# Ternary feed-forward: the bias products cut to 32 rows each, put together on four row groups, and moved directly behind the down projection

## The edit

The tile of b1 goes from 128 x 512 to 128 x 128: chunk f has its two rows at rows 32f and 32f+1, and the rest of its 32 rows is zero. The matmul of a chunk with b1 takes those 32 rows alone, against 32 rows of ones, so that the four of a step lie on the four row groups of the array. They are taken out of the chunks and issued one behind the other, directly behind the down projection, ahead of the wait for xl; at the start of a stage they come first of all. The layout of b1 and of the column that separates its remainder changes with it, and the two tiles of the preparation get 128 columns in place of 512.

```diff
--- before.py
+++ after.py
@@ -79,7 +79,7 @@
         self.wguT, self.wdT = keep("wguT", [P, 2 * FFN]), keep("wdT", [P, 3, C])
         self.w1q = keep("w1q", [P, F_HID], F32R)
         self.w2q = keep("w2q", [P, CHUNKS * C], F32R)
-        self.b1 = keep("b1", [P, F_HID], F32R)
+        self.b1 = keep("b1", [P, P], F32R)
         self.ones_row = keep("ones_row", [P, F_HID], F32R)
         self.ones128, self.windows_of = keep("ones128", [P, P], F32R), keep("windows_of", [P, P], F32R)
         self.biases = keep("biases", [P, sum(BIASES.values()) * C], F32R)
@@ -182,7 +182,7 @@
         q_chain = Chain(sem("q_chain"), 6)
         q_src = fp4.rearrange("p (b i) -> p b i", i=BLK)
 
-        b1_high = sb("b1_high", [P, F_HID], F32R)
+        b1_high = sb("b1_high", [P, P], F32R)
         total, scale, tern = sb("total", [P, 2]), sb("scale", [P, 2]), sb("tern", [P, 2, F_HID])
         totalled, summed = sem("totalled"), sem("summed")
         t_chain = Chain(sem("t_chain"), 5)
@@ -1665,12 +1665,16 @@
                         last = pe.transpose(xT[:, (2 * u + half) * P:(2 * u + half + 1) * P], xn[:, u, half, :], ident)
                 last.then_inc(xT_ps, 1)
 
+            def biases(k):
+                wait_done(pe, hl_ok, k * CHUNKS)
+                for f in range(CHUNKS):
+                    rows = slice(32 * f, 32 * f + 32)
+                    pe.matmul(hidden[f], core.b1[rows, :], core.ones_row[rows, :], start=True, stop=False)
+
             def up(k, chunks):
                 pe.wait_ge(xl_ok, done(k + 1))
                 for f in chunks:
                     w1 = core.w1q[:, f * P:(f + 1) * P]
-                    wait_done(pe, hl_ok, (k - 1) * CHUNKS + f + 1)
-                    pe.matmul(hidden[f], core.b1[:, f * P:(f + 1) * P], core.ones_row[:, :], start=True, stop=False)
                     pe.matmul(hidden[f], w1, xr[:, :], start=False, stop=False)
                     pe.matmul(hidden[f], w1, xl[:, :], start=False, stop=True).then_inc(h_ps, 1)
 
@@ -1693,6 +1697,7 @@
             def step(k, first, left):
                 down(k)
                 if left:
+                    biases(k + 1)
                     up(k + 1, range(2))
                 turn_y(k)
                 if left:
@@ -1700,6 +1705,7 @@
                 if left > 1:
                     turn_x(k + 2)
 
+            biases(0)
             turn_x(0)
             up(0, range(CHUNKS))
             turn_x(1)
@@ -2141,8 +2147,9 @@
     put("h_b_out", np.tile(h("b_out")[None, :], (P, 2)))
     put("W1T", i["L1_ffn_W1"].T)
     put("W2T", i["L1_ffn_W2"].T.reshape(CHUNKS, P, C).transpose(1, 0, 2).reshape(P, CHUNKS * C))
-    put("b1", np.tile(i["L1_ffn_b1"][None, :], (2, 1)))
-    put("minus_low", np.array([[0.0], [-1.0]]))
+    first, second = (np.arange(P) % 32 == n for n in range(2))
+    put("b1", np.where((first | second)[:, None], i["L1_ffn_b1"].reshape(CHUNKS, P).repeat(32, 0), 0.0))
+    put("minus_low", np.where(second, -1.0, 0.0)[:, None])
     put("b2", i["L1_ffn_b2"][:, None])
     put("wqT", i["L1_attn_b_wq"].reshape(C, 8, G_DIM).transpose(2, 1, 0).reshape(P, 8 * C))
     put("wk_upT", i["L1_attn_b_wk_up"].T)
```

## The computation

```python
x = x + _L1_ffn_ref(_layernorm(x, axis=-1), L1_ffn_W1, L1_ffn_b1, L1_ffn_W2, L1_ffn_b2)

def _L1_ffn_ref(x, W1, b1, W2, b2):
    def _quantize(W):
        gamma = jnp.mean(jnp.abs(W))
        return jnp.clip(jnp.round(W / (gamma + EPS)), -1.0, 1.0)
    Wq1 = _quantize(W1)          # 512 x 128
    Wq2 = _quantize(W2)          # 128 x 512
    h = jax.nn.relu(jnp.einsum('bsd,fd->bsf', x, Wq1) + b1)
    out = jnp.einsum('bsf,df->bsd', h, Wq2) + b2
    return out
```

## The kernel as it stood

| what | value |
|---|---|
| time, median of 3 runs | 2043.16 us (2039.17 to 2044.4) |
| the profiled execution's own time | 2044.69 us |
| its span in the profile | 2042.9 us |
| PE busy, share of the span | 1700.0 us, 83% |
| VectorE (DVE) busy | 1442.8 us, 71% |
| ScalarE (ACT) busy | 1077.0 us, 53% |
| first and last start of the matmul with b1 (L1673) | 1423.3 and 2035.0 us, 128 of them |
| granted clock of TensorE, 1940 to 2036 us | 0.98 of full speed |
| the same, 1440 to 1470 us | 1.00 of full speed |

### Its profile

The page is one execution under the profiler, slowest core; times in us unless marked ns, Lnnn a source line. Parts: engine busy times, 40 slices in busy tenths (PEclk is TensorE's granted clock), DMA queues, the critical chain, the costliest instruction groups (busy, mean ns, idle before and its releaser), DMA issues. The chain is left out here.

```text
span 2042.9 us, 42744 instructions
## 1 busy us (share of the span) xinstructions
PE 1700.0 (83%) x16625; PEld 1141.1 (56%) x16625; DVE 1442.8 (71%) x2996; ACT 1077.0 (53%) x1863; POOL 255.6 (13%) x375
## 2 busy tenths in 40 slices
PE   4899997677776888757777699997979999999698
PEld 2344443455553656535555465546756777777476
DVE  7455454799994788859999533456773888888666
ACT  1688887556654322136656200124863555555487
POOL 2000000000001332300000011450000222222100
PEclk9999999799997999969999799997996999999899
DMA  5000000000000000001111300590000000000011
GB/s 209 2 2 2 2 2 1 0 0 1 1 1 1 1 1 1 1 0 34 39 31 32 103 0 0 186 383 20 0 0 1 3 3 3 3 3 3 1 36 46
DMA packets 60224, 59.30 MB, mean 29 GB/s; under 512 B 1936, under 2 KB 59536, under 8 KB 59664
## 3 DMA queue, kind: packets, MB, share of 16 engines
q1 hardware_dynamic: 60048, 56.82, 8.2%
HBM read 48.03 MB, written 8.78 MB: 28 GB/s over the span
## 5 line engine op out<-in xcount | busy, mean ns | idle before, releaser
L634 ACT ACTIVATE spike_w<-banks 128x1024 f32<-128x1024 f32 x256 | 244.6, 1025 | 45.3 <-PE banks L669 44.2
L1857 ACT ACTIVATE gqa_pr<-banks 128x768 f32<-128x768 f32 x128 | 104.0, 813 | 82.1 <-PE banks L1988 82.1
L1005 PE MATMUL banks<-wguT,fp_xqT 128*128 128x352 f32 x256 | 124.3, 574 | 25.9 <-ACT fp_xqT L944 22.0
L683 PE MATMUL banks<-spike_w,spike_vp 128*32 128x256 f32 x2048 | 137.9, 387 | 3.1 <-ACT spike_w L634 1.4
L1405 PE MATMUL banks<-taps_w,hyena_xnT 128*128 128x384 f32 x384 | 131.4, 493 | 0.0
L1596 DVE SCALAR_TENSOR_TENSOR ternary_hl<-banks,ternary_hr 128x512 fp32r<-128x512 f32 x128 | 86.1, 691 | 63.0 <-ACT ternary_hr L1635 62.9
L1764 POOL TENSOR_TENSOR gqa_pr<-gqa_pr 128x256 f32<-128x256 f32 x128 | 92.7, 725 | 298.5 <-ACT gqa_pr L1857 298.5
L151 DVE BATCH_NORM_STATS2 st<-x 128x6 f32<-128x128 f32 (+1 forms) x512 | 109.6, 279 | 18.7 <-DMA x<-scratch 11.0
L1791 DVE RECIPROCAL gqa_total<-gqa_total 128x128 f32<-128x128 f32 x128 | 119.9, 941 | 1.5 <-ACT gqa_total L1863 1.5
L1006 PE MATMUL banks<-wguT,fp_xqT 128*128 128x352 f32 x256 | 111.5, 521 | 0.0
L1776 DVE TENSOR_REDUCE gqa_nmx<-banks 128x2 f32<-128x256 f32 x128 | 52.2, 408 | 82.8 <-PE banks L1977 82.8
(11 more groups left out here) (264 smaller groups left out, 4339.5 us busy)
## 6 DMA issues: line engine op xcount, KB each, us to landing
hyena_toep<-filters SPq DMA_DIRECT2D x64, 512.0 KB, 7.9
x<-in_x SPq DMA_DIRECT2D x4, 1024.0 KB, 14.6
scratch<-x SPq DMA_DIRECT2D x16, 256.0 KB, 2.1
x<-scratch SPq DMA_DIRECT2D x16, 256.0 KB, 2.7
out<-x SPq DMA_DIRECT2D x16, 256.0 KB, 2.3
raw_weights<-in_wr SPq DMA_DIRECT2D x1, 2400.0 KB, 17.4
weights<-in_wf SPq DMA_DIRECT2D x1, 1351.5 KB, 7.7
raw_weights<-in_wr SPq DMA_DIRECT2D x1, 1187.5 KB, 12.6
```

What stands on the lines that cost most here:

```text
L634: act.activation(w[:, u % RING, 2 * half:2 * half + 2, :, :].rearrange("p g m n -> p (g m n)"), banks_of(u, half).rearrange("p a n -> p (a ...
L683: last = pe.matmul(outs[32 * g:32 * g + 32, :], vp[:, s % 2, mh, UNITS * g + j, :], w[:, u % RING, g, mh, :], start=(j == 0 and mh == 0), ...
L1005: pe.matmul(gate[:, half, :], xT_half, core.wguT[:, 0:FFN], start=True, stop=True)
L1857: act.activation(pr[:, n % 2, u, :, 0:ROW], Y2, ACT.Exp).then_inc(expd, 1)
```

## A guess before measuring

The prediction took a loop through TensorE, ScalarE and VectorE as the bound of the 6.10 us ternary step. About 30 steps at 0.68 us gave 20 us, stage starts 1.8 us: sum 22 us, so 2021 us, range 2014 to 2030.

## Timing with the edit

New time over old: 0.9889, so faster.

The kernel takes 2018.82 us (median of 4 runs, 2017.6 to 2020.84) in place of 2041.16 us for the kernel before (4 runs, the same and one beside the changed kernel). The ratio is 0.9889, with a 95% interval of 0.9877 to 0.99: faster by 22.3 us.

What follows compares the result with a forecast made beforehand.

Steps and rivals of the forecast that it cites:

- Three products with b1 out of the front half of the loop: Ternary stages, xl to ScalarE's second evictions, 2.83 us: products of chunks 0, 1, 2 leave, 0.23 us each, saving 0.69 us.
- The back half of the loop: Ternary step, from ScalarE's second pair through last two hl, addition and next xl to TensorE's release: taken as 3.28 us.
- the prediction had 0.68: Gain per ternary step: from 6.10 us to 5.42 us, with a little allowed for hand-overs.
- ScalarE as the next bound: Ternary step: ScalarE idles only 0.24 and 0.53 us ahead of evictions, so it allows no less than 5.33 us.
- Four products on four row groups: Before the up projection: start within 0.03 us, cost about 0.3 us together, and fit where TensorE waits for xl.
- The clock does not fall: Ternary stages: feared fall of TensorE's granted clock, 1.0 to 0.5, would give about 2110 us; 0.03 for slower.
- The starts of the stages: Starts of both ternary stages: four products fewer between xl and the last chunk, 4 x 0.23 us each, 1.8 us.
- 30 steps with the full gain: Both ternary stages: 0.68 us gained over about 30 full steps, 20 us.

## Review

### Why the prediction was right, and where its sizes were off

The prediction said 2021 us with a range of 2014 to 2030; 2018.82 us were measured, against 2041.16 before.

**The main cause.** A step of the two ternary stages was a loop: xl releases TensorE, TensorE fills the hidden chunks, ScalarE and VectorE take them, VectorE adds to x and makes the next xl. The products with b1 stood inside that loop, between xl and the chunks, though they need no xl. Taken out, they run while VectorE still makes xl, and the step falls from 6.10 to 5.31 us; the two stages together fall by 23.3 us in the traces. That they cost nothing in these steps is shown by the kernel that has none of them: 5.31 us a step as well. What is left of the loop is 0.78 us from the up projection to the first eviction, 0.71 us to the first hl, 2.48 us of the four hl to the addition, 0.60 us to xl and 0.74 us to the next up projection. The place does most of it: moved with all 128 rows, they bring the step to 5.50 us and the kernel to 2022.3 us. The four row groups bring the last 0.2 us a step, since four full products (1.16 us from the last down product to the up projection) reach past xl, and four side by side (0.76 us at the least) do not.

**Three products with b1 out of the front half of the loop, from xl to ScalarE's second pair of evictions, 0.69 us: right.** It was 2.83 us and is 2.14 us.

**The back half of the loop, from that pair to the next up projection, held at 3.28 us: off by 0.11 us.** It is 3.17 us (from 1962.59 to 1965.76). The prediction counted the products of chunks 0, 1 and 2, but the fourth was in the loop as well: three products for a chunk came every 0.69 us, slower than ScalarE's evictions follow one another, so the fourth eviction waited for its chunk. With two products a chunk, a pair of evictions takes 1.09 us in place of 1.30, and VectorE's four hl run without a gap in 2.56 us. So the gain is 0.79 us a step, and the prediction had 0.68.

**ScalarE as the next bound, 5.33 us at the least: wrong.** The changed kernel steps in 5.31 us, with 0.15 and 0.28 us of idle time on ScalarE still there in the step shown. The floor came from a pair's 1.29 us, taken as work, but a merged row of the timeline holds the wait between its two evictions too: 0.60 us each, and back to back 1.09 us for both. With 0.8 us of normalisation taken off ScalarE in each step, the step was 5.30 us. The bound is the loop over VectorE: with the addition to x cut to half its columns, 0.27 us shorter, the step was 5.22 us, and then TensorE's own products, 5.20 us of them without a wait by the trace, stood right behind it.

**Four products on four row groups cost about 0.3 us and fit in TensorE's wait for xl: too low in the size, and by luck still fitting.** They take at least 0.33 us to begin behind a 128-row product and 0.43 us more until the next 128-row product can begin, 0.76 us in all. The kernel before had only 0.72 us from its last down product to the next up projection (1970.68 to 1971.40); as the rest of the step shrank, this way grew to 0.86 us, and so in the even run of the steps they fitted with about 0.1 us to spare. In the second step of each stage they did not: xl was ready 1.25 us before the up projection began, and without the four TensorE came to it 0.5 us sooner.

**The clock does not fall: right.** The granted clock stayed at 1.00 over the stretches read in both stages, and the changed kernel as a whole has 0.937, as before. At the start of the stages it was 0.50 for some 6 us in either kernel, and by how long varied: one of the two stages before had 0.64 over that stretch.

**The starts of the stages, four products fewer before the last chunk, 1.8 us, and 30 steps with the full gain: both too high.** From the first normalisation of a stage to the third making of xl it was 17.05 and 16.25 us, and is 16.04 and 16.22 us: 1.0 us. In the first step of the first ternary stage the four fewer gave 1.7 us, from the first product of the up projection to the last (4.86 us before, 3.15 us after, at 0.43 us a product, as the granted clock was 0.50), but the second step lost part of it again, since TensorE was then the late one. The full gain was made in 28 steps: the 13 further ones and the end of each stage. 28 x 0.79 and 1.0 are 23.1 us of the 23.3 us measured. That the prediction's sum of 22 us lies so close to the 22.3 us of the medians is in part luck: a step gain that was too small was covered by too many steps and too large a term for the starts. The preparation of b1, with fewer columns, showed nothing above the scatter of several us with which the first ternary stage begins.

### What to carry to other kernels

Look for the products in a loop of waits that do not need what the loop waits for, such as a bias that opens an accumulation, and put them ahead of the wait: here that alone brought 0.6 of the 0.8 us a step. Use fewer rows only where several row groups stand side by side; four a step, each alone between 128-row products, made this kernel 49 us slower. When a floor for an engine is worked out from a timeline, use the time of one instruction and the distance of those that follow at once, not a merged row, and trust the chain of waits of TensorE only after its weight loads have been looked at for waits.

### What the runs showed of the hardware

Passing between products of 128 and of 32 rows costs on both sides. In a stream of 512-column products at 0.23 us from start to start, a 32-row one begins 0.33 us behind a 128-row one, and the next 128-row one 0.43 us behind it: 0.76 us in all, against 0.47 for two full ones. The product after that is 0.34 us behind, and not 0.23, so that one 32-row product between full ones cost this kernel 0.4 us. The rows of the weight loads go with it: at a passage a weight load starts together with its product (both at 2014.18, and both at 2014.61), while between full products it starts with the product ahead (1971.98, for the product at 1972.21). Four on four row groups take as long as one alone: 0.77 us at the start of the first ternary stage of the changed kernel (from 1428.26 over 1428.59 to 1429.03), where xl was ready at 1427.78, and 0.76 us in the kernel with half the addition to x. The same four on one row group take 1.44 us, more than four full products with 1.16 us. I had expected the cost on entering alone, and about 0.1 us.
